# One semaphore for each gather slot of a two-layer graph network, and per-tile waits on TensorE in its first pass

### Which function is being tuned?

```python
# layer 0
hr  = einsum('ni,rio->rno', x, weight)              # 3 relations
msg = hr[rel_type, src] * norm[:, None]
x   = layernorm(x + relu(segment_sum(msg, dst)))
# layer 1
msg_in   = concat([x[src], x[dst], edge_features])
messages = silu(msg_in @ W1 + b1) @ W2 + b2
agg      = segment_sum(messages, dst) / clip(count, 1)
gate, transform = sigmoid([x, agg] @ Wg + bg), tanh([x, agg] @ Wt + bt)
u   = layernorm(gate * x + (1 - gate) * transform) * gamma + beta
x   = layernorm(x + u)
```

### Which lines change?

The four semaphores of each pass become 32 that both passes share, one for each tile slot of the ring. In pass one TensorE waits before each of the eight matmuls for the gather of that tile, where it waited once for all eight gathers. In pass two DVE waits for the eight semaphores of the group, one after the other, ahead of the same addition; the targets start from the 98 rounds that pass one has counted.

```diff
-        gathered = [b.sem(f"gathered{i}") for i in range(RING)]
+        landed = keep["landed"]
...
-                    ).then_inc(gathered[s % RING], 16)
+                    ).then_inc(landed[s % RING][u], 16)
...
-            def aggregate(out, onehot, s):
+            def aggregate(out, onehot, s, times=None):
                 for u in range(GROUP):
+                    if times is not None:
+                        pe.wait_ge(landed[s % RING][u], 16 * times)
                     last = nc.tensor.matmul(out, onehot[:, u * P:(u + 1) * P], G[s % RING][:, u * P:(u + 1) * P],
...
-                    pe.wait_ge(gathered[s % RING], 16 * GROUP * (STEPS // RING * i + s // RING + 1))
                     pe.wait_ge(acc_free, g + 1)
-                    aggregate(acc, S[s % 2], s).then_inc(agg_done, 1)
+                    aggregate(acc, S[s % 2], s, STEPS // RING * i + s // RING + 1).then_inc(agg_done, 1)
...
                     with dve.If(lo < hi):
                         wait_apart(dve, hx_done, base + hi, passed)
-                    dve.wait_ge(gathered[s % RING], 16 * GROUP * (STEPS // RING * i + s // RING + 1))
+                    for u in range(GROUP):
+                        dve.wait_ge(landed[s % RING][u], 16 * (GROUPS // RING + STEPS // RING * i + s // RING + 1))
                     dve.wait_ge(silu_done, g + 1)
...
+            "landed": [[b.sem(f"landed{i}_{u}") for u in range(GROUP)] for i in range(RING)],
```

More of the change, by code:

```diff
@@ L668, in phase_messages @@
         ea_used = b.sem("ea_used")
-        gathered = [b.sem(f"mgathered{i}") for i in range(RING)]
+        landed = keep["landed"]
         bc_ready = b.sem("bc_ready")
```

### What did one profiled run look like?

One profiled execution on the slowest core, in us unless ns is written; L12 is line 12 of the kernel. 1 busy time (PEld: TensorE's weight loads), 2 busy tenths in 40 slices (PEclk: granted clock), 3 DMA queues, 4 the chain that ended last, 5 costly groups with the idle time before them and its releaser, 6 DMA issues. The chain is left out here.

```text
span 8534.9 us, 104020 instructions
## 1 busy us (share of the span) xinstructions
PE 5026.4 (59%) x28572; PEld 4595.9 (54%) x28573; DVE 3597.8 (42%) x8478; ACT 715.1 (8%) x854; POOL 6260.2 (73%) x6355
## 2 busy tenths in 40 slices
PE   5334334444444444444677777777777777777863
PEld 3333333333444444444566666667676777777753
DVE  3222333333333333343544444444444444555559
ACT  1000000000000000000211111111111111111126
POOL 4777777777777777776377777777777777777774
PEclk7565666666666666666888888888888899989986
DMA  4222222222222222222522222222222222222221
GB/s 174 55 55 55 54 55 55 55 55 55 54 54 55 55 54 55 54 54 55 155 79 79 78 79 79 77 79 79 79 77 79 78 80 78 78 78 78 77 64 62
DMA packets 354551, 607.93 MB, mean 71 GB/s; under 512 B 152560, under 2 KB 191472, under 8 KB 352000
## 3 DMA queue, kind: packets, MB, share of 16 engines
q0 software_dynamic: 200704, 411.44, 18.6%
q1 hardware_dynamic: 78992, 135.95, 5.3%
q10 hardware_dynamic: 74352, 56.34, 2.1%
HBM read 556.71 MB, written 46.56 MB: 71 GB/s over the span
## 5 line engine op out<-in xcount | busy, mean ns | idle before, releaser
L690 POOL DMA_INDIRECT mG<-hs,mmeta_sb x3136 | 3086.7, 984 | 981.7 <-issue 953.3
L301 POOL DMA_INDIRECT G<-hr,idx x3136 | 2976.0, 949 | 1008.5 <-issue 991.1
L419 PE MATMUL ps<-G,S 128*128 128x128 f32 x6272 | 1327.0, 398 | 1954.5 <-DMA G<-hr,idx 1945.5
L419 PEld LDWEIGHTS ps<-G,S 128*128 128x128 f32 x6272 | 1250.5, 305 | 2022.8 <-issue 1482.0
L853 PE MATMUL ps<-Hd,ST 128*128 x6272 | 1098.2, 347 | 954.8 <-DVE ST L756 954.6
L853 PEld LDWEIGHTS ps<-Hd,ST 128*128 128x128 f32 x6272 | 1009.4, 252 | 1109.4 <-issue 1109.4
L823 DVE TENSOR_TENSOR pre<-ps,mG 128x1024 f32<-128x1024 f32 x392 | 480.1, 1225 | 1838.0 <-DMA mG<-hs,mmeta_sb 1715.8
L356 DVE TENSOR_SCALAR S<-iota_row,rel,w_sb 128x128 f32<-128x128 f32 x3136 | 847.8, 364 | 14.4
L859 PE MATMUL ps<-A,mS 128*128 128x129 f32 x6272 | 847.0, 292 | 5.2 <-ACT A L731 5.2
L859 PEld LDWEIGHTS ps<-A,mS 128*128 128x128 f32 x6272 | 826.4, 211 | 5.4 <-ACT A L731 5.4
L847 PE MATMUL ps<-w1e_sb,ea 128*128 128x256 f32 x3136 | 741.9, 379 | 0.0
(11 more groups left out here) (117 smaller groups left out, 2928.7 us busy)
## 6 DMA issues: line engine op xcount, KB each, us to landing
ea<-in_edges SPq DMA_DIRECT2D x392, 256.0 KB
G<-hr,idx POOLq DMA_INDIRECT x3136
mG<-hs,mmeta_sb POOLq DMA_INDIRECT x3136
hr<-hr_stage ACTq DMA_DIRECT2D x14, 1344.0 KB, 6.6
xT_sb<-in_xT SPq DMA_DIRECT2D x14, 448.0 KB, 4.8
x_in<-in_x SPq DMA_DIRECT2D x14, 448.0 KB, 5.2
x<-nx_sb ACTq DMA_DIRECT2D x14, 448.0 KB, 4.0
x1T<-x1T_sb ACTq DMA_DIRECT2D x14, 448.0 KB, 4.4
```

What stands on the lines that cost most here:

```text
L301: nc.gpsimd.indirect_dma_start(out=G[s % RING][:, u * P:(u + 1) * P], out_offset=None, in_=hr, in_offset=bass.IndirectOffsetOnAxis(ap=idx[ ...
L419: last = nc.tensor.matmul(out, onehot[:, u * P:(u + 1) * P], G[s % RING][:, u * P:(u + 1) * P], start=(u == 0), stop=(u == GROUP - 1))
L690: nc.gpsimd.indirect_dma_start(out=G[s % RING][:, u * P:(u + 1) * P], out_offset=None, in_=hs, in_offset=bass.IndirectOffsetOnAxis(ap=meta ...
```

### How long did it take before?

| | |
|---|---|
| time, median of 3 runs | 8547.27 us (8532.06 to 8548.9) |
| span of the profiled execution | 8534.9 us |
| POOL busy | 6260.2 us (73%) |
| PE busy | 5026.4 us (59%) |
| DVE busy | 3597.8 us (42%) |
| ACT busy | 715.1 us (8%) |
| gathers of pass one, first and last start | 103.2 and 4033.7 us |
| gathers of pass two, first and last start | 4178.1 and 8219.3 us |
| mean granted TensorE clock | 0.755 of full speed |

### What was expected?

The prediction took GpSimd's one-after-another gathers to bound both passes, with the same 6,272 gathers issued. About 3 us less at the end of pass one, perhaps a few more for the stretch, gave 8546 us, between 8526 and 8585.

### Did it help?

The kernel needs nearly the same time, 0.46% more.

The changed kernel takes 8574.14 us (median of 4 runs, 8566.8 to 8586.35), the kernel before 8539.67 us (4 runs, 8520.37 to 8548.9): a ratio of 1.0046, 95% interval 1.003 to 1.0062. The medians are 34.5 us apart; by the ratio the change costs about 39 us. The profiled execution of the changed kernel spans 8584.5 us, that of before 8534.9 us.

What follows compares the result with a forecast made beforehand.

Steps and rivals of the forecast that it cites:

- Both passes are bound by GpSimd's gathers.: Both passes: GpSimd issues one gather after another, 2976.0 us of gathers in pass one and 3086.7 in pass two, plus gaps.
- The tile-by-tile waits of TensorE gain nothing but about 3 us at the end of pass one.: Pass one: TensorE ends groups some 3 us sooner but then waits for gathers; only the last group's about 3 us pays.
- In pass two seven of the eight waits are met before the last gather lands, so the addition starts when it did.: Pass two, before `pre`: VectorE already idles 4.92 us where the eight waits stand, so `pre` starts no later.
- The addition keeps its place in pass two, and the 40 ns of stretch on each gather there stay.: Pass two: `pre` does not move, so the stretch of 40 ns stays as it was.
- The strongest way to a slower kernel: the one-hots move against the gathers and stretch them.: Pass one: 15 ns more on 3,136 gathers would give about 8590 us; slower by over 0.2% had chance 0.21.
- the likeliest case: Whole kernel: no measurable change, 8546 us expected; within 0.2% had chance 0.66.
- VectorE's long idle time ahead of the addition: Pass two, ahead of `pre`: VectorE idles 4.92 us for the gathers, where the eight waits would stand.

### Why was the prediction wrong?

Three words first. A gather's landing is the moment when its tile has arrived in the buffer. The one-hot of pass two is `mS`, the 128 x 1024 matrix of destinations that VectorE writes for each group. The stretch is what GpSimd's gathers take over their usual 0.944 us, most of it because they start while VectorE writes a one-hot.

The main cause of the slowdown: in pass two the eight separate waits put VectorE's addition of the gathered rows (`pre`) 220 ns behind the last landing of a group instead of 24 ns. The one-hot that VectorE writes after it comes later too, so more of it is left when a gather starts: gathers that start with 0.4 to 0.6 us of a group's first one-hot left went from 56 to 191, those with 0.2 to 0.4 us from 204 to 91. The gathers of pass two lose 37 us more to it (984 to 996 ns each). The timed loss is 0.46%, about 39 us.

- *Both passes are bound by GpSimd's gathers.* Right. In the traces of all eight kernels that were run, each pass took 3916 us and the stretch of its gathers, whatever VectorE and TensorE did beside it.
- *The tile-by-tile waits of TensorE gain nothing but about 3 us at the end of pass one.* Right. The gap from the last gather to the last addition shrank from 10.28 to 7.71 us, and with the change in pass one alone the kernel took 0.9994 of the time before (0.9984 to 1.0003).
- *In pass two seven of the eight waits are met before the last gather lands, so the addition starts when it did.* This is the step that failed. Seven are indeed met, but a met wait still has to be carried out. The program carried them out in another order than that of the landings: the wait for the last tile stood on the third of five instructions (four wait instructions and the addition), and each of the two steps from there to the addition took 95 to 98 ns. With the same eight waits in reverse order, so that the addition itself waits for the last tile, the time was 0.9996 of before (0.9987 to 1.0006). With none of the new semaphores, but with the wait for the gathers moved from the addition to an instruction of its own and one more semaphore instruction behind that, so that the addition came 231 ns behind the landing, it was 1.0033 of before (1.0023 to 1.0042).
- *The addition keeps its place in pass two, and the 40 ns of stretch on each gather there stay.* It follows from the failed step and fell with it: 40 ns became 52.
- *The strongest way to a slower kernel: the one-hots move against the gathers and stretch them.* The mechanism was the right one and was named with the right price (15 ns more on each gather; it was 12), but it was put into pass one, where a one-hot is eight short instructions of 0.36 us, and the mean gather stayed within 1 ns. (They do hold gathers, by little: one that starts with 0.20 to 0.25 us of such an instruction left takes 87 ns longer, the median of 51 before the change.) It happened in pass two, where one instruction of 1.23 us writes the whole one-hot. With that instruction cut into eight, the kernel before took 0.9885 of its time and the changed kernel 0.9895 of that same time: the stretch is what the delay costs.

The time lies within the range that was given (8526 to 8585 us), but the likeliest case was no change, and slower had been given a chance of 0.21 alone. VectorE's long idle time ahead of the addition, 4.9 us, was read as room for any number of waits. What mattered was not that idle time but the instructions behind the last event, and where VectorE's next long instruction then falls on GpSimd, which hardly ever waits for another engine.

What is left open: in the kernel before, an addition put 1.16 us behind the landing cost 0.28%, where a shift of all one-hots in the trace of before had promised 1% less time; the stretch did not follow from one shift. The profiled execution after the change is 49.6 us longer than the one before; 36.8 us of that is pass two, and some 12 us are in the start of pass one and in the phase between the passes, which vary by as much from trace to trace.

### What carries over to other kernels?

When one wait is split into several, look at which of them the consumer carries out last: the event that comes last belongs on the consumer itself, since every wait instruction behind it delays the consumer even when it is met. On the engine that bounds a stage, look for instructions whose duration varies and at what runs on the other engines when they start; a delay on an engine with ample idle time can still be paid there. Where VectorE has to write a large tile from two SBUF operands beside gathers that GpSimd issues, several short instructions can beat one long one, though VectorE itself works longer.

### What did the runs show of the hardware?

A gather is not merely slowed by a VectorE instruction with two SBUF operands: in pass two its extra time is what was left of that instruction less 0.13 us, up to 1.05 us, while instructions with an operand in PSUM leave it at 0.944 us. In pass one, the instructions that write the one-hot, which read one tile and two columns of scalars, all in SBUF, stretch gathers too.

The hold goes the other way as well, but for a short time only. Before the change the durations of the 489 one-hots of pass two are 1224 ns (shortest), 1226 (median) and 1298 (longest), and all 21 that took over 1230 ns started between 41 ns ahead of a gather's start and 20 ns behind it. Each of them ended as if it had started some 30 ns after the gather. One of these, with its gather (start us, us, instruction):

```profile
4440.96 1.28 DVE L752 TENSOR_TENSOR mS<-iota_row,mrel 128x1024 f32<-128x1024 f32 x1
4440.99 0.94 POOL L690 DMA_INDIRECT mG<-hs,mmeta_sb  x1 [0.30 <-issue]
```

The gather is not stretched here. From 46 ns after the start of a one-hot it is the gather that is held, at that point by about 1.05 us. The Trainium skill ("SBUF — State Buffer", "SBUF: two separate sides") has the pair of ports held by whichever started first for the whole instruction; for VectorE starting first the trace agrees, for the gather starting first it does not: a one-hot that starts further into the gather's 0.944 us takes its usual 1226 ns.

The paced matmuls of pass one lowered TensorE's granted clock. One stretch of pass one, before (busy us of PE, weight loads, DVE, ACT and POOL, granted clock, DMA share, GB/s):

```profile
1000.00:2000.00 1000.00, 407.59 (x1888) 383.45 (x1888) 324.06 (x1230) 0.00 (x0) 756.30 (x800) 0.62 0.21 55
```

and after:

```profile
1000.00:2000.00 1000.00, 612.14 (x1884) 426.23 (x1884) 321.58 (x1226) 0.00 (x0) 756.90 (x799) 0.54 0.21 54
```

With 16 matmul instructions in a burst of some 3.7 us every ten us or so the clock was 0.62 on average; with a pair of 0.8 us at every landing it was 0.54, close to the lower of its two levels (1.2 GHz, which is 0.5). It cost nothing that could be measured (0.9994 of the time before with the change in pass one alone): a pair takes 0.8 us, and the next gather follows some 1.25 us after the one before it.
